# Regrouping the order of TensorE's work in a fused GCN and attention kernel

### What is the reference?

```python
def _gcn_layer(x, adj, W, b):
    support = jnp.einsum('bnf,fh->bnh', x, W)
    return jnp.einsum('bnm,bmh->bnh', adj, support) + b
...
    scores = jnp.einsum('bhqd,bhkd->bhqk', q, k) * SCALE
    mask = (adj_matrix + bond_matrix)[:, None, :, :]
    scores = scores * mask
    attn = jax.nn.softmax(scores, axis=-1)
    ctx = jnp.einsum('bhqk,bhkd->bhqd', attn, v)
...
    x = _layernorm(x + _L0_gnn_ref(x, adj, ...), axis=-1)
    x = _layernorm(x + _L1_gnn_ref(x, adj, adj, ..., 512), axis=-1)
```

### What was edited?

Jobs come ahead of the scores, and the turns behind them, in each odd pair (`jobs_first`); in each even pair the order is context, turns, scores, jobs. The context matmuls lag four slots more, the later stages two. The last graph takes the same order in place of its own. In the first two iterations units of jobs are placed otherwise, 18 transposes are added ahead of the first job, and the first stacks are built head by head. ScalarE and VectorE follow the same orders. Declarations, comments and the earlier slots of the split of x are left out of the diff here.

```diff
     12: [(2, AX, 3, 4), (2, AX + 1, 3, 4)],
-    13: [(2, H1, 0, 1), (2, H1 + 1, 0, 1), (2, H1, 1, 2), (2, H1 + 1, 1, 2)],
+    13: [(2, H1, 0, 1), (2, H1, 1, 2), (2, H1 + 1, 0, 2)],
     14: [(2, S2, 0, 1), (2, S2 + 1, 0, 1), (2, S2, 1, 2), (2, S2 + 1, 1, 2)],
-    15: [(2, H2, 0, 2), (2, H2 + 1, 0, 2)],
+    15: [(2, H2, 0, 4)],
 }
 SECOND = {
-    0: [(1, H2, 2, 4), (1, H2 + 1, 2, 4)],
+    0: [(1, H2 + 1, 0, 4)],
     1: [(1, S3, 0, 1), (1, S3 + 1, 0, 1), (1, S3, 1, 2), (1, S3 + 1, 1, 2)],
...
     5: [(1, X_T, 0, 1), (1, X_T + 1, 0, 1)],
-    6: [(2, ADJ_T + 2, 0, 1)],
+    6: [(2, AX, 0, 2)],
     7: [(1, K0, 0, 1), (1, Q0, 0, 1)],
-    8: [(1, V, 0, 1), (1, V + 1, 0, 1)],
-    9: [(1, K1, 0, 1), (2, ADJ_T + 3, 0, 1)],
-    10: [(2, AX, 0, 2)],
-    11: [(2, AX, 2, 4)],
-    12: [(2, AX + 1, 0, 2)],
-    13: [(2, AX + 1, 2, 4)],
-    14: [(2, H1, 0, 1), (2, H1 + 1, 0, 1)],
-    15: [(2, H1, 1, 2), (2, H1 + 1, 1, 2)],
+    8: [(1, V, 0, 1), (2, ADJ_T + 2, 0, 1), (1, V + 1, 0, 1)],
+    9: [(2, ADJ_T + 3, 0, 1), (1, K1, 0, 1)],
+    10: [(2, AX, 2, 4), (2, AX + 1, 0, 1)],
+    11: [(2, AX + 1, 1, 4)],
+    12: [(2, H1, 0, 1), (2, H1 + 1, 0, 1), (2, H1, 1, 2), (2, H1 + 1, 1, 2)],
 }
...
 LAST = {0: [(0, Q1, 0, 1)]}
+WARM = {(-2, 8): 18}
 RELU_JOBS = (H1, H1 + 1, H2, H2 + 1)
...
-RINV_LAG, PV_LAG, CTX_LAG, WO_LAG, Y2_LAG, STATS2_LAG, NORM2_LAG = 7, 9, 11, 13, 15, 15, 17
+RINV_LAG, PV_LAG, CTX_LAG, WO_LAG, Y2_LAG, STATS2_LAG, NORM2_LAG = 7, 13, 13, 15, 17, 17, 19
 SPLIT_X_SLOTS, LO_OF_X_SLOTS = (2, 4), (4, 5, 6, 7)
+EARLY_SPLIT_X_SLOTS, EARLY_LO_OF_X_SLOTS = (0, 1), (0, 1, 2, 3)
 RESIDUAL_SLOTS, X_WITH_BIAS_SLOTS = (8, 9, 10, 11), (16, 18, 20, 22)
...
+        def jobs_first(b, pair):
+            return pair % 2 == 1 and bool(units_in(b, pair) or units_in(b, pair - 1))
         def jobs_in(b, pair):
...
+        def stacked(graph, g, count):
+            b, off = graph
+            n = 16 * STACK_DMAS * (b + off + count - (g == 0))
+            return None if n <= 0 else n
         def by_vector(g, slot):
...
-                if exists((b, 1)) and not (starting((b, 1)) and (g, t) == (0, "q")):
+                if exists((b, 1)):
                     sp.wait_ge(job_done, finished((b, 1), {"k": (K0, K1), "q": (Q0, Q1)}[t][g]))
...
                             part[:, g, :].bitcast(F32)).then_inc(stack_ready[g], 16)
+            def first_stacks():
+                for h in range(GROUP):
+                    for t, j in (("k", K0), ("q", Q0)):
+                        if h == 0:
+                            sp.wait_ge(job_done, ended[0, j])
+                        for term in range(TERMS):
+                            part = qk[t][term % 2 if t == "q" else term // 2]
+                            sp.dma_start(stack[t][DH * term:DH * (term + 1), h, :].bitcast(F32),
+                                         part[h:P:GROUP, 0, :].bitcast(F32)).then_inc(first_stack_ready[h], 16)
...
                     load_mask(b, 0)
-                stack_group(b, 0, "k")
-                stack_group(b, 0, "q")
+                if b < 0:
+                    first_stacks()
+                else:
+                    stack_group(b, 0, "k")
+                    stack_group(b, 0, "q")
                 load_x(b)
...
                              ident[0:2 * FC, 0:2 * FC]).then_inc(b_turned, 1)
+            def keep_warm(b, n):
+                if n and b >= BIASES_AT:
+                    pe.wait_ge(b_ready, 1)
+                for _ in range(n):
+                    pe.transpose(b_ps[:, 0:P], ident[:], ident[:])
...
                 g, t = divmod(step, NT)
-                if i % (SLOTS // GROUPS) == 0:
-                    pe.wait_ge(stack_ready[g], due(graph, 16 * STACK_DMAS, 16 * STACK_DMAS))
+                if starting(graph) and i < GROUP:
+                    pe.wait_ge(first_stack_ready[i], 16 * STACK_DMAS)
+                elif i % (SLOTS // GROUPS) == 0 and (n := stacked(graph, g, 1)) is not None:
+                    pe.wait_ge(stack_ready[g], n)
...
                     first, second = 2 * p, 2 * p + 1
-                    if b >= B - 1:
+                    if jobs_first(b, p):
+                        for unit in units_in(b, p):
+                            job(*unit)
                         scores(b, first)
-                        turn(b, first)
                         scores(b, second)
-                        out_product(b, second)
-                        turn(b, second)
-                        context(b, second)
-                        turn_reciprocals(b, second)
-                    else:
                         turn(b, first)
...
                         turn(b, second)
+                    else:
                         context(b, second)
                         turn_reciprocals(b, second)
+                        turn(b, first)
+                        out_product(b, second)
+                        turn(b, second)
                         scores(b, first)
                         scores(b, second)
-                    for unit in units_in(b, p):
-                        job(*unit)
+                        keep_warm((b, p), WARM.get((b, p), 0))
+                        for unit in units_in(b, p):
+                            job(*unit)
                     for n, (w, turn_at, _) in enumerate(QKVO):
...
-                    if (n := due(graph, 16 * STACK_DMAS, 0)) is not None:
+                    if (n := stacked(graph, g, 0)) is not None:
                         act.wait_ge(stack_ready[g], n)
+                    elif g == 0 and not starting(graph):
+                        for h in range(GROUP):
+                            act.wait_ge(first_stack_ready[h], 16 * STACK_DMAS)
                     act.activation(qk[t][0][:, g, :], bank, ACT.Identity,
...
-            def stack_first_queries():
-                act.wait_ge(job_done, ended[0, Q0])
-                for term in (2, 3, 0, 1):
-                    act.dma_start(stack["q"][DH * term:DH * (term + 1), 0:GROUP, :].bitcast(F32),
-                                  qk["q"][term % 2][:, 0, :].bitcast(F32)).then_inc(stack_ready[0], 16)
             def split_x(b, k):
...
                         exponentials(b, i)
-                        copy_turned(b, i)
+                        if not jobs_first(b, p):
+                            copy_turned(b, i)
                     for i in (2 * p, 2 * p + 1):
-                        if i in SPLIT_X_SLOTS:
-                            split_x(b, SPLIT_X_SLOTS.index(i))
+                        slots = EARLY_SPLIT_X_SLOTS if b < 0 else SPLIT_X_SLOTS
+                        if i in slots:
+                            split_x(b, slots.index(i))
                     for graph, j in jobs_in(b, p):
                         job(graph, j)
-                    if (-1, Q0) in [(b, j) for _, j in jobs_in(b, p)]:
-                        stack_first_queries()
+                    if jobs_first(b, p):
+                        for i in (2 * p, 2 * p + 1):
+                            copy_turned(b, i)
                     for layer in range(3):
...
                     outs = [(graph, j - OUT3) for graph, j in jobs_in(b, p) if OUT3 <= j < X_T]
-                    if b >= B - 1:
-                        mask_scores(b, first)
+                    copy_reciprocals(b, second)
+                    residual2(b, second)
+                    normalise_context(b, second)
+                    moments2(b, second)
+                    if not jobs_first(b, p):
                         copy_turned(b, first)
-                        mask_scores(b, second)
-                        copy_reciprocals(b, second)
-                        residual2(b, second)
-                        normalise_context(b, second)
-                        moments2(b, second)
-                        variance2(b, second)
-                        normalise2(b, second)
-                    else:
-                        copy_reciprocals(b, second)
-                        residual2(b, second)
-                        normalise_context(b, second)
-                        moments2(b, second)
-                        copy_turned(b, first)
-                        variance2(b, second)
-                        normalise2(b, second)
+                    variance2(b, second)
+                    normalise2(b, second)
+                    if not jobs_first(b, p):
                         mask_scores(b, first)
...
                             job(graph, j)
+                    if jobs_first(b, p):
+                        mask_scores(b, first)
+                        mask_scores(b, second)
+                        copy_turned(b, first)
                     for n, (w, _, split_at) in enumerate(QKVO):
```

More of the change, by code:

```diff
@@ L214, in gcn_attention_kernel @@
         stack_ready = [sem(f"stack_ready{g}") for g in range(GROUPS)]
+        first_stack_ready = [sem(f"first_stack_ready{h}") for h in range(GROUP)]
         v_ready = [sem(f"v_ready{g}") for g in range(GROUPS)]
@@ L1105, in iteration @@
```

(5 more changed lines are left out.)

### Where does the old version spend its time?

How to read it: one execution, slowest core, us unless ns; L and a number is a source line. 1 busy time by engine, 2 the same in 40 slices (tenths; PEclk the granted TensorE clock), 3 DMA queues, 4 the chain that set the end, 5 groups by cost and what they waited for, 6 DMA issues and landing times.

```text
span 1199.6 us, 29997 instructions
## 1 busy us (share of the span) xinstructions
PE 1165.0 (97%) x10706; PEld 1005.5 (84%) x10706; DVE 934.4 (78%) x2615; ACT 770.5 (64%) x1756; POOL 349.4 (29%) x906
## 2 busy tenths in 40 slices
PE   7889999999999999999999999999999999999887
PEld 5769888888888889888888888888888888988765
DVE  4558787887978788687887878788787887877777
ACT  3346666766666667666666666676666676665664
POOL 3213141422414233141322314233141322313131
PEclk9989999999999999999999999999999999999999
DMA  7293947558385655938557395655938556474760
GB/s 215 29 148 61 176 66 136 108 76 168 54 171 85 84 143 74 173 59 160 94 75 159 54 180 77 107 126 76 174 51 167 95 75 150 68 123 67 115 98 19
DMA packets 93169, 129.99 MB, mean 108 GB/s; under 512 B 7384, under 2 KB 44384, under 8 KB 93024
## 3 DMA queue, kind: packets, MB, share of 16 engines
q1 hardware_dynamic: 92448, 127.04, 59.9%
q10 hardware_dynamic: 576, 1.05, 0.6%
HBM read 44.18 MB, written 8.39 MB: 44 GB/s over the span
## 4 chain that ended last, share of the span: by engine, by line
PE 92%; DMA 3%; DVE 3%; issue 1%; ACT 1%; SPq 0%; POOL 0%; ACTq 0%; POOLq 0%; DVEq 0%
PE job L451 36%; PE turn L582 18%; PE ctx_ps L608 10%; PE score L564 9%; PE job L520 8%; PE ctx_ps L636 5%; PE ctx_ps L619 3%; DMA q_stack<-q_l 2%; PE job L499 2%; PE job L536 1%; DVE probs L801 1%; DMA adj_in<-in_adj 0%; SPq L384 0%; DVE probsT L814 0%; DVE hids_l L922 0%
## 5 line engine op out<-in xcount | busy, mean ns | idle before, releaser
L694 ACT ACTIVATE probs<-probs,shift 128x512 f32<-128x512 f32 x512 | 366.0, 719 | 54.8 <-POOL shift L1048 54.4
L801 DVE CUSTOM_DVE_ANT_0 probs<-score,mask 128x512 f32<-128x512 f32 x512 | 332.8, 685 | 75.6 <-PE score L564 72.5
L1048 POOL TENSOR_SCALAR shift<-rowmax 128x1 f32<-128x1 f32 x512 | 109.8, 215 | 685.3 <-DVE rowmax L801 683.8
L582 PE MATMUL turn<-ident,probs 128*128 128x128 f32 x2048 | 281.3, 273 | 2.9 <-ACT probsT L682 0.8
L682 ACT ACTIVATE probsT<-turn 128x512 f32<-128x512 f32 x376 | 221.6, 589 | 74.0 <-PE turn L582 73.9
L582 PEld LDWEIGHTS turn<-ident,probs 128*128 128x128 f32 x2048 | 239.5, 141 | 32.8 <-issue 5.6
L564 PE MATMUL score<-k_stack,q_stack 128*128 128x512 f32 x512 | 187.4, 442 | 10.6 <-DMA q_stack<-q_l 9.4
L608 PE MATMUL ctx_ps<-probsT,v_use 128*32 128x128 f32 x4096 | 138.5, 276 | 0.0
L608 PEld LDWEIGHTS ctx_ps<-probsT,v_use 128*32 128x32 f32 x4096 | 104.2, 110 | 21.8 <-issue 21.8
L716 ACT ACTIVATE prod_h<-job 128x512 fp32r<-128x512 f32 x96 | 57.6, 600 | 99.7 <-PE job L520 54.2
L694 ACT ACTIVATION_READ_ACCUMULATOR probs<-probs,shift 128x1 f32 x512 | 99.7, 195 | 0.0
(11 more groups left out here) (114 smaller groups left out, 2423.6 us busy)
## 6 DMA issues: line engine op xcount, KB each, us to landing
mask<-in_adj SPq DMA_DIRECT2D x64, 256.0 KB, 4.9
k_stack<-k_h SPq DMA_DIRECT2D x64, 256.0 KB, 5.6
k_stack<-k_l SPq DMA_DIRECT2D x64, 256.0 KB, 7.4
q_stack<-q_h SPq DMA_DIRECT2D x62, 256.0 KB, 8.5
q_stack<-q_l SPq DMA_DIRECT2D x62, 256.0 KB, 10.3
adj_in<-in_adj SPq DMA_DIRECT2D x15, 1024.0 KB, 15.7
x_in<-in_x SPq DMA_DIRECT2D x16, 512.0 KB, 14.8
v_use<-v_new SPq DMA_DIRECT2D x32, 256.0 KB, 13.6
```

Source lines behind the costliest of these rows:

```text
L582: last = pe.transpose(turn_ps[k % 2][:, c * P:(c + 1) * P], probs[:, ring, c * P:(c + 1) * P], ident[:])
L694: act.activation(ring, ring, ACT.Exp, bias=shift[:, k % 8:k % 8 + 1], scale=SCORE_SCALE, accum_out=rowsum[:, step % 2, h:h + 1]).then_inc( ...
L801: dve.tensor_tensor_reduce(probs[:, soft(b, i), :], score_ps[i % 2][:], mask[:, t, :], 1.0, float(np.finfo(np.float32).min), ALU.mult, ALU ...
L1048: pool.tensor_scalar(shift[:, h:h + 1], rowmax[:, h:h + 1], -SCORE_SCALE, None, ALU.mult).then_inc(shift_ready, 1)
```

### What were the times without the change?

| | before |
|---|---|
| time, median of 3 | 1200.71 us (1200.48 to 1201.79) |
| the profiled execution: time, span | 1201.78 us, 1199.6 us |
| PE busy | 1165.0 us (97%) |
| DVE busy | 934.4 us (78%) |
| ACT busy | 770.5 us (64%) |
| POOL busy | 349.4 us (29%) |
| chain that ended last | PE 92%, DMA 3%, DVE 3% |
| PE waiting for the query stack's DMA | 9.4 us, 2 waits |
| PE waiting for the first adjacency | 5.9 us, 1 wait |
| mean granted PE clock, 50 to 80 us | 0.85 |

### What was predicted before the run?

The prediction took TensorE to bound the kernel nearly everywhere. It summed 1200.7 - 10 (passages) - 6.5 (start) - 1 (added transposes) + 4 (back-to-back jobs) = 1187 us, range 1174 to 1202.

### Did it help?

New time over old: 1.3418, so slower.

The changed kernel took 1609.08 us (median of 4, 1602.59 to 1622.68) against 1200.6 us: a ratio of 1.3418, 95% interval 1.333 to 1.3505. It is a third slower. The profiled execution took 1608.97 us, its span is 1606.9 us.

The account below looks back on a forecast made before the run.

Parts of the forecast that it names:

- late masks: VectorE's masks behind an odd pair's job work: claimed covered by two turns, context and two more turns, so no time charged.
- late masks and jobs split into halves: Strongest other way: 1.5 us more holes a graph, 21 us, with a weaker start ending at 1206 us; slower had 0.12.
- Passages from fp32 to fp32r: TensorE's switches into fp32r scores: 0.08 us each, one in two goes, 120 in all, about 10 us off.
- Back-to-back jobs: Even pair's jobs running straight into the odd pair's on TensorE: new holes, 4 us added over 14 graphs.
- three places a graph: Second support, last transposed adjacency, H1 behind AX: 0.1 us lost at each.
- The start: First scores' wait for the query stack and slow matmuls: about 6.5 us off, plus 1 us for 18 added transposes.
- the added transposes: 18 transposes added at the start, run while TensorE waits for data: 1 us off.

### Why was the prediction wrong?

The forecast was 1187 us (1174 to 1202, a chance of 0.12 for slower), and the kernel took 1609.08 us, 408 us more than before.

**The main cause.** The context matmuls and the transpose of the reciprocals behind them were put four slots later, while VectorE's widening of the reciprocals (the copy that spreads them out for that transpose) into the single buffer `rinv_wide` kept its place. From then on the widening, issued in the odd pair of each step, had to wait for a transpose that TensorE makes only in the next pair, behind the odd pair's jobs, scores and turns and the next pair's context. In VectorE's queue the odd pair's job work and masks stand behind that widening, and TensorE's next scores need those masks: so once in a step the two engines waited for each other instead of overlapping. VectorE stood 524.0 us at the widening in 122 places, TensorE 210.7 us at the scores. With the widening alone issued four slots later the kernel took 1240.71 us, and with the widening at its old lag, its wait kept, but moved behind the pair's job work and masks 1240.94 us: 368 of the 408 us hang on the place of that one copy, shown both ways. The jobs-first order makes the wait dearer: with the widening at its old place and every pair in one order the kernel took 1320.67 us, and with the widening later as well 1215.04 us, so there the wait cost 106 us.

The Trainium skill, "PSUM — Partial Sum Buffer", section "Engine vs sequencer instructions", has the queues of ScalarE, VectorE and GpSimdE as strictly first in, first out. The trace agrees: at 706.74 us VectorE had finished, the scores it was to mask were under way at 707.05, and it masked none of them until 712.25, behind a copy that waited until 709.93.

**The step that failed.** The prediction said of the late masks: "VectorE also masks behind an odd pair's job work, but two turns, context and two more turns cover it." It took the turns, the context and the turns of the next pair as time in which VectorE could work on them. It did not follow what VectorE itself waits for ahead of that work, though the diff showed the lag of the context going from 9 to 13 with the widening's lag left at 7. VectorE stood still in just that time: in one such place it waited 3.18 us ahead of the widening at 709.93 us, and TensorE then waited 2.39 us for its masks. The way of ending slower that it named, late masks and jobs split into halves, touched the right place, but at 21 us and without the wait that runs through the other engine. Its sum was wrong too: 1187 us and 21 more are 1208 us, not 1206, before any weaker start.

**The clock.** Against the run with the widening later, on the same instructions, TensorE's idle time grew by 220 us (277.5 against 57.5) and its busy time by 148.5 us (1329.4 against 1180.9). The mean granted clock of 0.927, taken as a mixture of the two levels, 2.4 and 1.2 GHz, is about 235 us of the span at the lower one; with the widening later it is 0.992, or 20 us. Ahead of the scores, where the idle time lay, TensorE had waited 1.8 us on average in 118 places. The trace after has TensorE busy for 213 us at the lower level, the one with the widening later for 14. Half of the difference, some 100 us, is an estimate of what the lower level took of the 148.5 us, if every matmul there runs at half speed; the rest would be short waits that a running matmul hides, which no run separates. The low clock is a consequence of the waits and part of the 368 us, not a second cause: with the wait moved behind the masks it is 0.992 too. The Trainium skill, "TensorE: Matmul & The Clock Gate", section "What's actually happening", calls the throttled state the default that activity releases; the trace agrees, with 0.93 granted in the windows that are 82 to 83% busy and 1.00 in the full ones before.

**Passages from fp32 to fp32r, forecast 10 us off.** The prediction counted 0.08 us for each change of TensorE from plain fp32 work to the fp32r scores, and saved one in two. What it read at the scores was right: two scores behind jobs took 0.46 to 0.47 us, two behind turns 0.54 to 0.55. But it read one side alone. The transposed reciprocals, followed by turns instead of scores, took 0.16 to 0.17 us up to the next start instead of 0.08, so what the scores saved was lost again ahead of them: with the widening later the scores took 0.51 us a graph less and the reciprocals 0.6 us more. The scores saved it in six of the eight odd pairs only, as in two of them the jobs end with fp32 transposes of the adjacency. Scores, turns, reciprocals and adjacency together took 0.34 us a graph less than before (25.17 against 25.51), some 5 us in 15 graphs.

The transposed reciprocals in the trace before:

```profile
470.19 0.33 PE L619 MATMUL ctx_ps<-ident,rinv_wide 128*128 128x128 f32 x1
470.27 0.70 PE L564 MATMUL score<-k_stack,q_stack 128*128 128x512 f32 x2
```

And with the widening issued four slots later:

```profile
478.54 0.33 PE L655 MATMUL ctx_ps<-ident,rinv_wide 128*128 128x128 f32 x1
478.70 1.04 PE L618 MATMUL turn<-ident,probs 128*128 128x128 f32 x8
```

**Back-to-back jobs, forecast 4 us lost.** An even pair's jobs now run straight into the odd pair's, and the prediction gave three places a graph 0.1 us each. They lost 0.31 to 0.36 us each, 1.0 us a graph. The largest hole was not among the three: the feature transposes, 1.75 us longer, wait for a layer norm that VectorE finishes behind the masks of the pair ahead. That is 2.8 us a graph where 0.3 had been forecast, some 39 us in 14 graphs. The jobs-first order by itself, priced with the widening out of the way, cost 25.7 us (1240.71 against 1215.04) where it should have brought 8 to 10. So the side would have been wrong without the main cause too.

**The start, forecast 7.5 us off.** Building the first stacks head by head and placing jobs ahead of them was to save 6.5 us, the added transposes 1 us. The first scores moved from 72.93 to 66.36 us and the first turns from 79.73 to 76.07 us, but the fourth head's scores waited 2.52 us for their stack, and the third pair of scores came at 81.17 us, where before it came at 80.52: it waited for a mask that VectorE made at 80.42, behind a job of its own pair. In the trace after:

```profile
75.73 0.50 PE L599 MATMUL score<-k_stack,q_stack 128*128 128x512 f32 x1 [2.52 <-DMA q_stack<-q_l]
76.07 1.03 PE L617 MATMUL turn<-ident,probs 128*128 128x128 f32 x8
...
79.81 0.69 DVE L977 TENSOR_TENSOR prod_l<-job,prod_h 128x512 fp32r<-128x512 f32 x1 [8.62 <-ACT prod_h L754]
80.42 0.68 DVE L835 CUSTOM_DVE_ANT_0 probs<-score,mask 128x512 f32<-128x512 f32 x1
...
81.17 1.41 PE L599 MATMUL score<-k_stack,q_stack 128*128 128x512 f32 x2 [4.07 <-DVE rowmax L835]
```

So by the third pair of scores nothing of it was left. With every pair in one order and the widening later they came at 80.87 us. What the 18 added transposes bring was not tested by itself.

### What carries over to other kernels?

When a lag of one stage is changed in a software pipeline, list every wait that names that stage's semaphore, in both directions: also those that only free a single buffer. Compare the pair in which each waiting instruction is issued with the pair in which its event is now made. Here a wait for the next pair's event was harmless as its own pair's last instruction on VectorE and ruinous ahead of work that TensorE needed: the same copy cost 368 us or nothing. And before work is moved from behind a cover to a pair's head, ask of its inputs, too, where in their engine's queue they stand.

### What did the runs show of the hardware that was not expected?

What two fp32r scores take longer behind fp32 work than behind fp32r work (0.54 to 0.55 us against 0.46 to 0.47), the single fp32 transpose ahead of them takes less: behind the 128x32 context matmuls, the transposed reciprocals took 0.08 us up to an fp32r score and 0.16 to 0.17 us up to an fp32 turn, in every one of eight places a graph. The two differences are the same 0.08 us, so joining fp32 groups saved nothing at these places. What makes the difference was not tested.

With the widening issued four slots later, this window of a steady stretch shows TensorE busy 71.45 of 73 us at full clock:

```profile
300.00:373.00 73.00, 71.45 (x665) 61.50 (x664) 55.96 (x162) 48.77 (x109) 20.55 (x56) 1.00 0.61 108
```

TensorE, 2.1% idle here, still took 3.5% more time for a graph than before (74.06 us against 71.57), since waits shorter than a matmul's stay in the pipe are counted as busy; the 0.31 us lost where the second layer waits for its support, for one, is in no row of idle time. The distances between starts show such waits, the busy share does not.
